# Two attentions: a new order of their stages, bias added by blocks, and the parts of q and k kept in memory once each as overlapping runs

## The diff under test

The six products of parts are now taken in the order 0, 0, 1, 0, 1, 2 of q's parts against 2, 1, 0, 0, 1, 0 of k's. Each of these is two runs of three that overlap: q's are the slots 0 to 2 and 1 to 3 of a store of four (0, 0, 1, 2), k's the slots 0 to 2 and 2 to 4 of a store of five (2, 1, 0, 1, 0). So there are nine writes of 64 KB a unit (four, three and two for the parts 0, 1 and 2) in place of six of 64 to 192 KB, while the fetches move as much as before. In the second attention the six bias matmuls of `T2` and `T3` become eight that cover half of the output rows each: four with 128 rows for the parts 0 and 1 together, and four with 64 rows for part 2, with only 64 of the 128 columns of a head for one of the halves. That attention has a fourth `va` buffer, and the orders of both attentions are other ones.

```diff
@@ -600,8 +600,15 @@
 NPP = HEADS // 2
 
 
-SPREAD = ((0, 1), (0, 0), (0, 2), (1, 0), (1, 1), (2, 0))
-NSLOT = len(SPREAD)
+STORED = ((0, 0, 1, 2), (2, 1, 0, 1, 0))
+NSLOT = max(len(s) for s in STORED)
+
+
+def products(slots, u, qk, q):
+
+    row, step = NPP * 512, HD * NPP * 512
+    shift = len(STORED[qk]) - 3
+    return bass.AP(slots.tensor, ((2 * u + qk) * 2 + q) * NSLOT * step, [[shift * step, 2], [row, 3 * HD], [1, row]])
 
 
 def in_order(order, stages, count):
@@ -615,23 +622,23 @@
 
 
 ORDER1 = {
-    "PE": (("S0", 0, 0), ("S1", 0, 0), ("turn", None, 1), ("O4", 0, -2), ("T3", 1, -2), ("project", None, 1),
-        ("O6", 0, -2), ("T0", 0, -1), ("S2", 0, 0), ("V0", 1, -2), ("T1", 0, -1), ("S3", 0, 0), ("V1", 1, -2),
-        ("T2", 0, -1), ("O2", 1, -2), ("S0", 1, 0), ("v", None, 1), ("O4", 1, -2), ("T3", 0, -1), ("S1", 1, 0),
-        ("O6", 1, -2), ("S2", 1, 0), ("T0", 1, -1), ("turn_max", 0, 0), ("V0", 0, -1), ("T1", 1, -1),
-        ("S3", 1, 0), ("V1", 0, -1), ("T2", 1, -1), ("O2", 0, -1), ("turn_max", 1, 0)),
...
-    "SP": (("fetch_q", None, 0), ("store", 1, -3), ("spread0", None, 1), ("spread1", None, 1),
-        ("spread2", None, 1), ("fetch_k", None, 1), ("store", 0, -2)),
+    "PE": (("S2", 1, -2), ("T2", 0, -3), ("O2", 1, -4), ("v", None, 0), ("S3", 1, -2), ("O4", 1, -4),
+        ("T3", 0, -3), ("O6", 1, -4), ("S0", 0, -1), ("turn_max", 0, -2), ("S1", 0, -1), ("T0", 1, -3),
+        ("V0", 0, -3), ("turn_max", 1, -2), ("T1", 1, -3), ("V1", 0, -3), ("S2", 0, -1), ("T2", 1, -3),
+        ("O2", 0, -3), ("turn", None, 1), ("S3", 0, -1), ("T3", 1, -3), ("S0", 1, -1), ("O4", 0, -3),
+        ("project", None, 1), ("O6", 0, -3), ("T0", 0, -2), ("S1", 1, -1), ("V0", 1, -3), ("T1", 0, -2),
+        ("V1", 1, -3)),
...
+    "SP": (("spread0", None, 1), ("spread1", None, 1), ("spread2", None, 1), ("store", 1, -4),
+        ("fetch_k", None, 1), ("fetch_q", None, 1), ("store", 0, -2)),
 }
...
@@ -669,7 +676,7 @@
         xn, xT = sb("xn", 2, [P, T, V]), sb("xT", 2, [P, 2, P])
         parts, rest = sb("parts", 2, [P, 3, NTP], BF16), sb("rest", 2, [P, NTP])
         qst, kst = sb("qst", 3, [P, NA, NTP], BF16), sb("kst", 3, [P, NA, NTP], BF16)
-        va = sb("va", 3, [P, T, HEADS, VW])
+        va = sb("va", 4, [P, T, HEADS, VW])
         mx, m2 = sb("mx", 2, [P, Q, 2, NA]), sb("m2", 2, [P, Q, 2, 2, NA], BF16)
         mT = sb("mT", 2, [2 * HEADS, NU], BF16)
         pr = sb("pr", 2, [P, 4, NA, NU])
@@ -677,6 +684,7 @@
         on, onT = sb("on", 2, [P, Q, V]), sb("onT", 2, [P, P])
         hres, hout = sb("hres", 3, [P, T, V]), sb("hout", 2, [P, Q, V])
         bias3, brest = one("bias3", [P, 3, HEADS, P], BF16), one("brest", [P, HEADS, P])
+        pair3, low3, twice = one("pair3", [P, HEADS, P], BF16), one("low3", [P, 2, 2, P], BF16), one("twice", [P, 64], BF16)
         chunk = [ctx.enter_context(nc.psum_tensor(f"a1_s{u}", [P, 2, 512], F32)) for u in range(2)]
         tchunk = ctx.enter_context(nc.psum_tensor("a1_t", [P, 2, 512], F32))
         fb = ctx.enter_context(nc.psum_tensor("a1_f", [P, 512], F32))
@@ -700,26 +708,23 @@
                         if r == 0 and p >= 2:
                             sp.wait_ge(sem(f"stack{(p - 2) % 3}"), 64 * ((p - 2) // 3 + 1))
                         for qk in range(2):
-                            at = [n for n, pair in enumerate(SPREAD) if pair[qk] == r]
-                            step = at[1] - at[0] if len(at) > 1 else 1
-                            sp.dma_start(slots[p % 2, qk, at[0]:at[-1] + 1:step, :, :].rearrange("n r t -> r n t"),
-                                         parts[p % 2][64 * qk:64 * qk + 64, r, :].unsqueeze(1)
-                                         .broadcast_to([64, len(at), NTP])).then_inc(sem(f"slots{p % 2}"), 16)
+                            for n in [n for n, part in enumerate(STORED[qk]) if part == r]:
+                                sp.dma_start(slots[p % 2, qk, :, n, :, :], parts[p % 2][64 * qk:64 * qk + 64, r, :]) \
+                                    .then_inc(sem(f"slots{p % 2}"), 16)
                     return stage
 
                 def fetch(qk):
                     dst = (qst, kst)[qk]
 
                     def stage(p):
-                        sp.wait_ge(sem(f"slots{p % 2}"), 96 * (p // 2 + 1))
+                        sp.wait_ge(sem(f"slots{p % 2}"), 144 * (p // 2 + 1))
                         if p < 3:
                             sp.wait_ge(sem("ones"), 3)
                         else:
                             sp.wait_ge(sem("t_ps"), 8 * (p - 2))
                         for q in range(2):
                             sp.dma_start(dst[p % 3][64 * q:64 * q + QR, :, :],
-                                         slots[p % 2, qk, :, 32 * q:32 * q + 32, :]
-                                         .rearrange("n (d a) t -> n d (a t)", a=NA)).then_inc(sem(f"stack{p % 3}"), 16)
+                                         products(slots, p % 2, qk, q)).then_inc(sem(f"stack{p % 3}"), 16)
                     return stage
 
                 def store(g):
...
+                low, high = slice(0, V), slice(V, P)
+                for r in range(2):
+                    nc.vector.tensor_copy(pair3[half[r], :, low], bias3[half[1], r, :, low])
+                    nc.vector.tensor_copy(pair3[half[r], :, high], bias3[half[0], r, :, low])
+                    nc.vector.tensor_copy(twice[half[r], :], K.identb[half[r], half[r]])
+                    mine = bias3[:, 2, :, :].rearrange("p (c q a) i -> p c q a i", q=2, a=2)[:, :, r]
+                    for c in range(2):
+                        nc.vector.tensor_copy(low3[half[r], c, :, low], mine[half[1], c, :, low])
+                        nc.vector.tensor_copy(low3[half[r], c, :, high], mine[half[0], c, :, low]) \
+                            .then_inc(sem("bias"), 1)
...
-                        act.wait_ge(sem("pv_ps"), 4 * (p - 2))
+                        act.wait_ge(sem("pv_ps"), 4 * (p - 3))
...
@@ -1020,12 +1035,20 @@
                                                         qst[p % 3][rows, 2 * c + a, toks(g)],
                                                         start=a == 0, stop=a == 1 and t == 0, tile_position=(64 * q, 0))
                         if t == 1:
-                            for r in range(3):
+                            for q in range(2):
+                                for x in range(2):
+                                    h, cols = 4 * c + 2 * q, slice(0 if x else V, P)
+                                    nc.tensor.matmul(
+                                        tchunk[half[x], q, :].rearrange("p (a m) -> p a m", a=2)[:, :, 0:cols.stop - cols.start],
+                                        twice[:, :], pair3[:, h:h + 2, cols], start=False, stop=False,
+                                        tile_position=(0, 64 * x))
+                            for x in range(2):
                                 for q in range(2):
-                                    h = 4 * c + 2 * q
+                                    cols = slice(0 if x else V, P)
                                     last = nc.tensor.matmul(
-                                        tchunk[:, q, :].rearrange("p (a m) -> p a m", a=2)[:, :, 0:P],
-                                        K.identb[:, :], bias3[:, r, h:h + 2, :], start=False, stop=r == 2)
+                                        tchunk[half[x], q, :].rearrange("p (a m) -> p a m", a=2)[:, :, 0:cols.stop - cols.start],
+                                        K.identb[half[q], half[q]], low3[half[q], c, :, cols], start=False,
+                                        stop=True, tile_position=(64 * q, 64 * x))
                         last.then_inc(sem("t_ps"), 1)
                     return stage
 
@@ -1075,18 +1098,18 @@
 
 
 ORDER0 = {
-    "PE": (("turn", None, -5), ("S1", None, -7), ("V0", None, -9), ("project", None, -5), ("V1", None, -9),
-        ("T0", None, -8), ("v", None, -5), ("O2", None, -9), ("T1", None, -8), ("O4", None, -9),
-        ("turn_max", None, -7), ("S0", None, -6), ("O6", None, -9)),
...
-    "SP": (("fetch_q", None, -4), ("spread0", None, -3), ("spread1", None, -3), ("spread2", None, -3),
-        ("store", None, -8), ("fetch_k", None, -3)),
+    "PE": (("S1", None, -4), ("V0", None, -6), ("V1", None, -6), ("T0", None, -5), ("v", None, -2),
+        ("O2", None, -6), ("T1", None, -5), ("turn_max", None, -4), ("S0", None, -3), ("O4", None, -6),
+        ("turn", None, -1), ("O6", None, -6), ("project", None, -1)),
...
+    "SP": (("spread0", None, -2), ("store", None, -7), ("spread1", None, -2), ("spread2", None, -2),
+        ("fetch_k", None, -2), ("fetch_q", None, -2)),
...
-        slots = nc.dram_tensor("slots", (2, 2, NSLOT, HEADS * HD, 512), BF16, kind="Internal").ap()
+        slots = nc.dram_tensor("slots", (2, 2, 2, NSLOT, HD * NPP, 512), BF16, kind="Internal").ap()
```

More of the change, by code:

```diff
@@ L617 @@
 ORDER1 = {
[5 rows of a table removed]
[L623 to L626, removed]
[4 rows of a table removed]
```

(49 more changed lines are left out.)

## The program it belongs to

```
h = token_stage(x)
h = h + attn0(layernorm(h))        # windows of 64 tokens
h = h + ffn0(layernorm(h))
h = h + attn1(layernorm(h))        # windows of 256 tokens
h = h + ffn1(h)

def attn(x):
    q, k, v = split(x @ w_qkv + b_qkv)
    s = q @ k.T * scale + bias[rel_idx]
    return softmax(s) @ v @ w_proj + b_proj
...
```

## Where the time went without the edit

| what | value |
|---|---|
| median of 3 runs | 2197.02 us (2187.57 to 2198.64) |
| the profiled execution | 2203.81 us, its span 2202.0 us |
| busy: TensorE matmul / VectorE / ScalarE / GpSimd | 1720.0 / 1411.3 / 927.2 / 776.8 us |
| first attention, scores | from 390.5 to 763.6 us of the span |
| second attention, scores | from 1098.3 to 1745.7 us of the span |
| issue of one write to `slots` on SyncE, median | 615 ns (first attention), 610 ns (second) |
| issue of one read of `slots`, median, k / q | 750 / 694 ns (first), 755 / 701 ns (second) |
| issue to landing of a DMA on `slots`, min / median / max | 2.0 / 3.3 / 5.3 us |

### Profiler output for the unedited kernel

One profiled execution on the slowest core, in us unless ns is written; L12 is line 12 of the kernel. 1 busy time (PEld: TensorE's weight loads), 2 busy tenths in 40 slices (PEclk: granted clock), 3 DMA queues, 4 the chain that ended last, 5 costly groups with the idle time before them and its releaser, 6 DMA issues. The chain is left out here.

```text
span 2202.0 us, 46525 instructions
## 1 busy us (share of the span) xinstructions
PE 1720.0 (78%) x18406; PEld 903.3 (41%) x18406; DVE 1411.3 (64%) x3452; ACT 927.2 (42%) x1331; POOL 776.8 (35%) x1016
## 2 busy tenths in 40 slices
PE   0766695788888726999378889889888839999998
PEld 0523363455555513444135445445445422222322
DVE  1455476677777624665478788878788525665664
ACT  0034300444444402555146556656556514444443
POOL 0022224577777522333233333333333112222221
PEclk9887797788888867999679999999999959999999
DMA  1000012555555401211133333333333110000100
GB/s 39 1 0 0 0 39 67 154 168 152 160 156 155 119 18 29 45 39 30 53 95 93 84 100 92 92 90 94 89 91 96 39 36 18 22 20 20 29 15 15
DMA packets 166631, 146.11 MB, mean 66 GB/s; under 512 B 92127, under 2 KB 145554, under 8 KB 166418
## 3 DMA queue, kind: packets, MB, share of 16 engines
q1 hardware_dynamic: 157202, 133.69, 21.9%
q0 software_dynamic: 9216, 9.50, 1.6%
HBM read 70.72 MB, written 71.31 MB: 65 GB/s over the span
## 5 line engine op out<-in xcount | busy, mean ns | idle before, releaser
L920 ACT ACTIVATE a_pr<-a_t 128x1024 f32<-128x1024 f32 x256 | 262.1, 1024 | 135.4 <-PE a_t L1026 93.0
L828 DVE TENSOR_REDUCE a_mx<-a_s 128x4 f32<-128x1024 f32 x256 | 304.3, 1219 | 7.1 <-PE a_s L986 2.6
L2392 DVE TENSOR_TENSOR f_act<-f_act,f_pg 128x1024 f32<-128x1024 f32 x128 | 156.1, 1220 | 126.0 <-ACT f_act L2447 103.7
L2447 ACT ACTIVATE f_act<-f_ph,f_b 128x1024 f32<-128x1024 f32 x128 | 139.5, 1116 | 62.7 <-PE f_ph L2512 62.5
L986 PE MATMUL a_s<-a_kst,a_qst 48*128 48x256 bf16 x1024 | 100.4, 288 | 73.2 <-DMA a_qst<-slots 68.5
L778 POOL DMA_DIRECT2D a_qst<-a_mT x128 | 71.0, 557 | 224.9 <-ACT a_mT L912 221.6
L2036 DVE SCALAR_TENSOR_TENSOR f_g<-f_pl,f_nt,f_gate 128x512 f32<-128x512 f32 x128 | 90.2, 746 | 89.8 <-PE f_pl L2124 89.8
L2512 PE MATMUL f_ph<-f_xT,f_w 64*128 64x512 f32 x512 | 146.1, 648 | 0.0
L1043 PE MATMUL a_o<-a_pr,a_va 128*32 128x256 f32 x2048 | 140.0, 388 | 4.7 <-DVE a_hout L861 4.7
L825 DVE TENSOR_TENSOR a_s<-a_s,a_biasS 128x512 f32<-128x512 f32 x128 | 88.6, 692 | 80.0 <-PE a_s L986 80.0
L2537 PE MATMUL f_py<-f_act,f_w 128*64 128x512 f32 x512 | 138.1, 618 | 0.4 <-DVE f_act L2392 0.4
(11 more groups left out here) (412 smaller groups left out, 3718.7 us busy)
## 6 DMA issues: line engine op xcount, KB each, us to landing
slots<-a_parts SPq DMA_DIRECT2D x128, 192.0 KB, 3.4
a_kst<-slots SPq DMA_DIRECT2D x128, 192.0 KB
a_qst<-slots SPq DMA_DIRECT2D x128, 192.0 KB
slots<-a_parts SPq DMA_DIRECT2D x128, 128.0 KB, 3.2
slots<-a_parts SPq DMA_DIRECT2D x128, 64.0 KB, 2.9
f_hin<-h_attn SPq DMA_DIRECT2D x32, 256.0 KB, 3.2
h_tower<-lg SPq DMA_DIRECT2D x16, 256.0 KB, 2.0
a_hin<-h_tower POOLq DMA_DIRECT2D x32, 128.0 KB, 4.9
```

Source lines behind the costliest of these rows:

```text
L828: nc.vector.tensor_reduce(mx[g % 2][:, t, :, 2 * c:2 * c + 2], f, AX.X, ALU.max) \
L920: nc.scalar.activation(pr[g % 2][:, s, :, :].rearrange("p h n -> p (h n)"), banks(tchunk), ACT.Exp).then_inc(sem("p"), 1)
L2392: nc.vector.tensor_tensor(act2[e % 2][:, :, :], act1[e % 2][:, :, :], pg[:, :, :], ALU.mult) \
L2447: nc.scalar.activation(act1[e % 2][:, :, :].rearrange("p q n -> p (q n)"), ph[e % 2][:, :, :].rearrange("p q n -> p (q n)"), ACT.Gelu, bia ...
```

## Timing with the edit

The kernel now needs 54.1% more time.

The changed kernel takes 3387.94 us (median of 4 runs, 3384.19 to 3388.72) against 2197.83 us of the kernel before (4 runs): a ratio of 1.5406, 95% interval 1.5365 to 1.5447. About 1190 us are lost, and both attentions lose about the same. From the first scores to the start of the last maximum the first attention takes 954.5 us (408.9 to 1363.4) where it took 373.1, the second 1197.2 us (1719.7 to 2916.9) where it took 647.4.

The account below looks back on a forecast made before the run. VectorE, 16.3 us a unit, was to bound the second attention at an estimated 17.7 us with gaps: 2.3 us less, times 32, about 75 us; first attention nothing. Predicted 2120 us, between 2065 and 2185, against 2197.83 before.

Parts of the forecast that it names:

- together nothing: First attention: fewer bytes and a two-write last part against three more SyncE issues; net effect taken as nothing.
- The forecast's way to the slower side: SyncE filled for about 12.3 us of the first attention's 12 us unit, fetches over 2 us later: about 2230 us; slower 0.12.
- The gain of 75 us from orders and bias blocks: Second attention: unit falls to an estimated 17.7 us, 2.3 us less, times 32, about 75 us.
- The wait for the fetches in the second attention: TensorE's wait at each unit's first scores, 1.8 us a unit, should go with scores about one and a half units behind.
- The bias: Second attention: half-height bias matmuls appear to run beside each other, so 3.7 us a unit becomes about 2.1.
- waits of the new order's own: Second attention's new order meets waits of its own; with first-attention fetches over 2 us later, about 2230 us; slower 0.12.
- TensorE's need of 15.2 us a unit: Second attention: TensorE would need some 15.2 us a unit, down from 16.8, below VectorE's 16.3.
- that of the first, which the prediction left as it was: First attention: loses 1.7 us a unit to fetches, lead hardly changes at about 1.6 to 1.7 units; no gain taken.

## Looking back

### Why the prediction was wrong

**The main cause.** Forecast were 2120 us, measured 3387.94. The change moved fewer bytes over DMA transfers that ran on two of the core's sixteen DMA engines. The new layout made the outermost loop of every write and every read of q and k count two, and a transfer was spread over no more engines than that loop. The trace shows it where nothing else runs: 7 us in which no engine computes, TensorE waits for q and k, and the DMA share is 0.13 at 53 GB/s. A row takes as long as before, 46 ns written and 159 ns read; the rows read at one moment fell from six, the old reads' outermost loop, to two. Twelve microseconds of writes and fifteen of reads follow one another, and a unit of the first attention grew from 12 to 30.4 us. With writes and reads cut so that the outermost loop counts 32 and 24 rows, same bytes and same overlap, the kernel took 2366.19 us; with the two loops of the reads merely swapped, 2698.09 us; with the old layout and all else of the change, 2200.22 us.

The Trainium skill has this rule, in "DMA: Bandwidth & Descriptors", section "Why a DMA increments its semaphore by 16 and not by 1": the chip looks at the outermost loop with a count above one in each access pattern, on the memory side and on the SBUF side, and "picks the largest k ≤ 16 that divides both of those dim sizes". For 2 against 64 or 48 rows it gives two, and the share of 0.13 agrees. For the swapped loops, 24 against 48, it gives twelve. The DMA share there was 0.62 to 0.64, below twelve sixteenths (0.75), but its stretches take in the start of the reads; counted in the DMA records, the reads under way at one moment were most often twelve, as they were six in the kernel before (6 against 48) and eight with an outermost loop of eight (8 against 24).

**The step that failed.** The prediction took bytes and the number of issues as the price of the new layout: fewer bytes and a last part of two writes for it, a longer queue against it, together nothing. It took that nothing without reading the order of the loops in the new access patterns, and so had no term for the pace of a transfer, which cost most of the 1190 us. Its range of 120 us had no case for it either.

**The forecast's way to the slower side** was a full SyncE in the first attention, up to 2230 us. Its sum, fourteen issues at 615 ns and a landing of 3.3 us, gives 11.9 us and not the 12.3 that it states, which comes with the reads at their own 0.7 us. The mechanism is real but second. With the engines given back by cutting, SyncE issued for about 12 of 15.2 us in each unit of the first attention, and that kernel was 7% slower than the one before. In the changed kernel itself SyncE also stood still, for the other reason: issues behind slow transfers waited, the longest for 5.9 us, and four writes took 13.00 us.

**The gain of 75 us from orders and bias blocks** did not come either. With the old layout put back and those kept, the kernel took 2200.22 us, 0.4% less than before (0.1 to 0.7%).

- The wait for the fetches in the second attention was rightly read: it fell from 17.8 to 3.7 us in 200 us.
- The bias was mis-sized. The prediction wanted it to fall from 3.7 to about 2.1 us a unit; the two new groups were busy for 17.3 and 12.6 us in the 200 us in which the old one was busy for 36.7. Counted once where they overlap that is 26.7 us in ten units, so it is near 2.7.
- A new wait was not priced; the forecast had waits of the new order's own only in its way to the slower side. The new order issues one of a unit's two stores behind the writes. VectorE's sum into the output buffer waits for that store to land, 29.0 us in 200 us, and TensorE's values wait 23.0 us behind that. It takes back more than the fetches had given.
- TensorE's need of 15.2 us a unit did not come either: in the same 200 us it was busy for 172.41 us, against 170.58 before, some 17 us a unit. What the bias saved went to the values' matmuls, busy for 53.1 us instead of 43.4. In one unit TensorE stood for 1.66 us in that new wait, until 1302.66 us; the granted clock was 0.50 from 1301 to 1307 us, and sixteen of these matmuls took 1.93 us. In the same unit, from 1313.06 us on and at a granted clock of 1.00, sixteen took 1.07 us.
- Taken together, the second attention's stretch came from 647.4 to 616.1 us; that of the first, which the prediction left as it was, went from 373.1 to 386.2, with 74.8 us of TensorE's waits for its fetches instead of 52.8; and the time behind the second attention grew by 9 us. Whether a third output buffer, or the store ahead of the writes, would bring the gain was not tried.

**What stays open.** Of the loss, 87% is the two engines. The kernel with nine writes on 64 rows and eight reads, all spread wider, stayed 5.2% above the kernel before. In the first attention SyncE issues for 12.3 of 14.1 us and waits 1.4 us for the last writes to land, and that is nearly the whole unit. In the second the trace points at the store again: SyncE comes to it 11.9 us after it began the fetches, 8.4 us with the old layout, and VectorE's wait grew from 3.0 to 5.0 us a unit, most of the 2.3 us by which the unit grew. No run moved that store, so this is read from the queue and not shown. Nor did any run have the change's own nine writes and four reads, all spread wider, so what its three more issues alone cost is not known.

### What to carry to other kernels

Before pricing a transfer by its bytes, read the outermost loop of both access patterns: a new axis of size two in front cost far more here than the fewer bytes saved, and moving it inward in the reads alone gave back 690 us. In a profile the sign is a stretch where no engine computes, a transfer is waited for, and the DMA share stands still at a small fraction, here 0.13. And a wait that an order removes has to be followed to the next wait on the same chain, here an output buffer whose store stands late in the queue, before its length is booked as a gain.

### What the runs showed of the hardware

An issue is not a fixed price. The same write of 64 KB took SyncE a median of 1289 ns in the changed kernel's first attention, and 486 to 5724 ns at the extremes, and in one unit of that attention the long ones stand behind transfers that had not drained: four took 13.00 us while the rows of the fetches were still moving. Spread over more engines a write of 64 KB took a median of 596 ns. The shape of a pattern counts as well: a read of 24 rows as one loop was issued in 364 ns, as many rows as eight times three in about 652. A row of 4 KB took a median of 159 ns with most often two or eight under way at one moment, and 185 ns with twelve, in the kernel with the swapped loops. These are the lines of the changed kernel (issue on SyncE: minimum, median and maximum in ns):

```profile
L1183 SPq DMA_DIRECT2D slots<-a_parts x288: 486/1289/5724, 375.3 to 1333.6; - x144
L712 SPq DMA_DIRECT2D slots<-a_parts x288: 486/1488/5890, 1686.4 to 2866.7; - x144
```

With the slow transfers TensorE's granted clock was lower: 0.50, the lower of its two levels of 1.2 and 2.4 GHz, from 1009 to 1020 us, where TensorE had stood since 1002 us, 0.738 over the whole kernel against 0.881 before, and 0.874 with the old layout put back.
